# A decoder layer with mixture of experts on one core: weight pieces singly behind causal masks, two more experts converted on VectorE, the router's first pass earlier, output terms between row scores

## The chip, the cores and the metric

The kernel runs on one core of a Trainium2 chip. The metric is the device time of one execution, in microseconds; it was 795.59 us as the median of three runs (793.62 to 797.11). The profile comes from a further execution, which took 791.7 us with a span of 789.9 us from its first to its last instruction.

## The reference

The layer takes `x` (4 batches of 512 tokens of width 512) and a context (4 x 512 x 128). It computes:

```python
x = x + attention(layernorm(x))            # 16 heads of 32, 4 key/value heads, causal, rotary positions, biases
x = x + xattn(ctx, layernorm(x))           # 0.6 * sigmoid(si[:, None] + sj[None, :] + b) + 0.4 * layernorm(x)
x = x + ffn(layernorm(x))                  # 8 experts, the best two of each token, and one shared expert
# ffn: w = top2(softmax(h @ gate.T)), normalised to sum 1
#      sum over experts of w_e * (silu(h @ w1_e[:, :352]) * (h @ w1_e[:, 352:])) @ w2_e, plus shared(h)
```

All of it is in float32; the kernel gets close to that with 16-bit high and low parts of weights and activations and three matrix products for each (high x high, low x high, high x low).

## The kernel before

Every engine has its own instruction stream, written in program order, and semaphores join them. The work falls into four parts.

*Setup* (to about 62 us): projection of batch 0, its rotary embedding, the first row scores.

*Four batches of attention*. Within batch b TensorE runs `attend(b)`: 32 transposed score blocks u (`transposed_scores`, L1669), two for each of 16 (head group c, key tile j); ScalarE takes the exponential of each (`exps`, L923), GpSimd masks its diagonal block (`select`, L697), and TensorE multiplies by the values (`products`, L1655). Between these stand `row_scores` of later head groups (L1632, L1634), whose maxima VectorE takes (`row_maxima`, L1181, and the column of negated maxima, L1187 and L1189); TensorE turns these columns (L1622), ScalarE copies them (`negmax`, L911), SyncE moves them by DMA, and only then can the transposed scores of that head group be computed. When `attend(b)` is over comes the *transition*: the projection of batch b+1 (L1573, L1588), `rotate` on VectorE (L1147 to L1161), SyncE's loads of the stacked keys and queries, the output projection of batch b (`output`, L1698: four row tiles t, each of three parts), added by `add_output` (L1211), and the first 20 row scores of batch b+1 (ROWS 0 to 19, of which number 13 is the L1622 turn of head group 0).

*The shared expert* over 16 tiles of 128 tokens, after the last batch (about 408 to 538 us). Each tile i is `up` (L1763, 24 matmuls), silu on ScalarE (L1048), the gated product on VectorE (L1478), a turn (L1774), the high part on ScalarE (L1041), the low part on VectorE (L1483), `down` (L1784) and a copy on ScalarE (L1059); GpSimd adds the tile to `out` by an accumulating DMA (L768). Beside it run the last layer norms of batch 3 (`x2_post`, `form_x3`, `x3_stat`, `newton`, `form_h3`), the DMA transposes of its rows (L639), the router, in two passes (tiles 0 to 7 and 8 to 15: `best_two`, `weigh_pairs`, `rank_pairs`, `place_pairs`, with GpSimd's 16 scatters for each pass, L774), and the conversion of expert weights.

*The routed experts*: 39 tiles of 128 pairs, about 5.9 us each (538 to 776 us).

*Weights*. Nine sets of weights (0 is the shared expert, 1 to 8 the routed ones) go in float32 through one buffer, `stage`. By one way a set is converted in halves: ScalarE takes the high part (`high_part`, L941), scales the stage (`scale_stage`, L967), and GpSimd subtracts (`low_part`, L712: 8 instructions in a row for the first half, then 4 for the second), after which GpSimd loads the next set (L704). Sets 0 to 4 go that way: one at the end of each batch, and set 4 in the shared stage. By the other way a set is three pieces: ScalarE takes the high part (`high_piece`, L961), VectorE the low part in one instruction (`low_piece`, L1268), and SyncE loads the piece after next but one (`load_piece`, L569, which waits until the buffer's last piece is through). Sets 5, 8, 6, 7 (`LATE`) go that way, 12 pieces, all in the shared stage; tables say beside which tile each piece stands. The last two pieces are loaded behind the wait for the router's scatters, and TensorE begins the routed experts only when all are through.

## Time and profile before

| what | value |
|---|---|
| median of the runs | 795.59 us |
| the profiled execution | 791.7 us, span 789.9 us |
| TensorE busy with matmuls | 676.9 us (86%) |
| VectorE, ScalarE, GpSimd busy | 451.2, 319.7, 333.8 us |
| mean granted clock of TensorE | 0.925 of full speed |
| share of the chain that ended last | TensorE 47%, VectorE 22%, SyncE's queue 8% |

A busy share is an average over all parts. What a part is worth is read from the waits in it: a timeline row gives an instruction's start and length, and in brackets how long its engine had been idle before it and what ended that. A granted clock of 1.00 is 2.4 GHz, 0.50 is 1.2 GHz.

### The profile page before, as it was taken

The page shows a single profiled execution, that of the slowest core. Times are in us where ns is not written, and L with a number is a line of the kernel's source. Part 1 is how long each engine was busy: PE and PEld are TensorE (multiplying, and loading weights), DVE is VectorE, ACT ScalarE, POOL GpSimd, SP SyncE. Part 2 cuts the span into 40 slices and gives each one's busy share as a digit, 9 for nine tenths or more (in the row PEclk, how much of TensorE's full clock was granted, in tenths as well). Part 3 has the DMA queues.
Part 4 walks back from the last instruction along what each step waited for, and adds up shares of the span by engine and source line. Part 5 has one row for each costly group of instructions (what it writes and reads, how often), then busy time and mean ns, then how long its engine had stood idle before and what let it go on. Part 6 is the DMA issues. An engine that isn't in the chain of part 4 may idle for free.

```text
span 789.9 us, 13891 instructions
## 1 busy us (share of the span) xinstructions
PE 676.9 (86%) x4632; PEld 357.6 (45%) x4633; DVE 451.2 (57%) x987; ACT 319.7 (40%) x489; POOL 333.8 (42%) x427
## 2 busy tenths in 40 slices
PE   2779998798987989698887589859999999999993
PEld 2324444243442444333444345535555556566561
DVE  6887586788987989967877747622111111111110
ACT  3125734258244671456585435512222222222221
POOL 2023532335233451524634575842454445445332
PEclk9959999699995999969999789979999999999997
DMA  8223153402634034449137499889899888988833
GB/s 278 80 78 116 55 116 84 136 2 66 165 97 144 26 109 80 122 157 191 56 85 201 141 162 152 138 168 156 132 129 122 137 134 129 134 140 124 131 54 40
DMA packets 110435, 94.15 MB, mean 119 GB/s; under 512 B 70768, under 2 KB 85104, under 8 KB 110384
## 3 DMA queue, kind: packets, MB, share of 16 engines
q1 hardware_dynamic: 92080, 50.26, 30.5%
q0 software_dynamic: 17056, 42.25, 28.4%
q10 hardware_dynamic: 1248, 0.98, 0.5%
q8 instruction: 30, 0.49, 0.3%
q14 instruction: 21, 0.17, 0.1%
HBM read 43.31 MB, written 23.53 MB: 85 GB/s over the span
## 4 chain that ended last, share of the span: by engine, by line
PE 47%; DVE 22%; SPq 8%; ACT 7%; DMA 6%; issue 5%; POOL 4%; ACTq 1%; POOLq 0%; DVEq 0%
PE ps L1763 19%; PE ps L1784 11%; DVE W L1181 7%; PE ps L1655 5%; SPq L497 3%; PE ps L1632 3%; PE ps L1669 3%; SPq L503 3%; POOL metad L774 2%; PE ps L1774 2%; DMA arena<-arena 2%; DMA W<-arena 1%; DVE W L1187 1%; ACT W L841 1%; PE ps L1634 1%
## 5 line engine op out<-in xcount | busy, mean ns | idle before, releaser
L1763 PE MATMUL ps<-W,arena 128*128 (+1 forms) x1032 | 161.5, 313 | 1.7 <-issue 1.5
L1784 PE MATMUL ps<-W,arena 128*128 (+3 forms) x495 | 121.6, 392 | 14.4 <-DVE arena L1483 14.4
L1181 DVE TENSOR_REDUCE W<-ps 128x1 f32<-128x384 f32 (+3 forms) x176 | 106.8, 637 | 39.2 <-PE ps L1634 38.3
L1763 PEld LDWEIGHTS ps<-W,arena 128*128 128x128 f16 x1032 | 100.5, 97 | 53.4 <-issue 4.6
L1478 DVE SCALAR_TENSOR_TENSOR arena<-ps,arena 128x352 f32<-128x352 f32 x55 | 28.8, 524 | 130.4 <-ACT arena L1048 127.3
L697 POOL TENSOR_SCALAR_AFFINE_SELECT W<-W 128x256 f32<-128x256 f32 x128 | 55.7, 443 | 112.1 <-ACT W L923 111.0
L923 ACT ACTIVATE W<-ps 128x1024 f32<-128x1024 f32 (+3 forms) x128 | 83.1, 705 | 40.7 <-PE ps L1669 40.0
L1655 PE MATMUL ps<-W 128*32 128x128 f32 (+3 forms) x1024 | 85.8, 454 | 10.4 <-DVE arena L1195 6.1
L1632 PE MATMUL ps<-arena,W 96*128 96x128 f16 (+3 forms) x256 | 74.0, 352 | 17.3 <-DVE W L1181 9.3
L712 POOL TENSOR_TENSOR W<-stage,W 128x352 f16<-128x352 f32 (+1 forms) x60 | 50.5, 891 | 84.9 <-ACT stage L967 84.8
L1784 PEld LDWEIGHTS ps<-W,arena 128*128 128x128 f16 (+1 forms) x495 | 48.7, 100 | 69.8 <-DVE arena L1483 14.7
L1483 DVE TENSOR_TENSOR arena<-ps,arena 128x384 f16<-128x384 f32 x55 | 30.6, 557 | 83.7 <-ACT arena L1041 83.6
L1048 ACT ACTIVATE arena<-ps 128x352 f32<-128x352 f32 x55 | 25.5, 463 | 127.7 <-PE ps L1763 127.7
L797 POOL DMA_INDIRECT out<-arena x39 | 61.9, 1588 | 22.8 <-DMA out<-arena 14.8
L1041 ACT ACTIVATE arena<-ps 128x384 f16<-128x384 f32 x55 | 26.8, 488 | 85.5 <-PE ps L1774 85.5
L1573 PE MATMUL ps<-W 128*128 128x512 f16 x240 | 54.0, 380 | 2.9 <-DVE arena L1150 1.9
L1669 PE MATMUL ps<-W,arena 98*128 98x512 f16 (+3 forms) x256 | 52.4, 325 | 3.8 <-DMA W<-arena 2.9
L1632 PEld LDWEIGHTS ps<-arena,W 96*128 96x128 f16 x256 | 23.2, 105 | 65.8 <-DVE W L1181 45.1
L1634 PE MATMUL ps<-W 128*128 128x128 bf16 (+2 forms) x176 | 49.4, 281 | 0.0
L1655 PEld LDWEIGHTS ps<-W 128*32 128x32 f32 x1024 | 27.6, 111 | 46.7 <-issue 26.5
L788 POOL COPY arena<-arena 128x1 f32<-128x1 f32 x39 | 7.1, 183 | 98.0 <-ACT arena L1094 98.0
L1763 PE MATMUL ps<-W 128*128 128x352 f16 x288 | 47.0, 322 | 1.0 <-DVE W L1211 1.0
(170 smaller groups left out, 955.7 us busy)
## 6 DMA issues: line engine op xcount, KB each, us to landing
stage<-in_w POOLq DMA_DIRECT2D x6, 1408.0 KB, 7.1
W<-W SPq DMA_DIRECT2D x84, 64.0 KB, 2.0
W<-in_x SPq DMA_DIRECT2D x5, 1024.0 KB, 5.4
stage<-in_w POOLq DMA_DIRECT2D x6, 768.0 KB, 5.6
out<-arena SPq DMA_DIRECT2D x17, 256.0 KB, 2.0
stage<-in_w SPq DMA_DIRECT2D x6, 704.0 KB, 12.6
out<-arena POOLq DMA_DIRECT2D x16, 256.0 KB, 6.9
arena<-in_x SPq DMA_DIRECT2D x3, 1024.0 KB, 5.7
```

What stands on the lines that cost most here:

```text
L697: pool.affine_select(out=blk, in_=blk, compare_op=ALU.is_ge, fill=0.0, base=0, pattern=[[0, 2], [1, P]], channel_multiplier=-1).then_inc(m ...
L712: ins = pool.tensor_tensor(w_cols(s * WN, dst + n + at, n // LOW_CUTS[h]), stage[:, o + at:o + at + n // LOW_CUTS[h]], w_cols(s * WN, dst ...
L797: pool.indirect_dma_start(out[:, :], token_of(i), y_buffer(y_slot(j)), None, compute_op=ALU.add)\
L923: a.activation(pT[:, u % 4, :, 0:n], ps[:, 2 * (u % 2):2 * (u % 2) + 2, 0:n], ACT.Exp, scale=SC)\
L1181: v.tensor_reduce(m[:, g, t, h:h + n], ps[:, 7 - i % 2, 0:n * w].rearrange("p (h w) -> p h w", h=n), AX.X, ALU.max).then_inc(m_ok, 1)
L1573: ins = pe.matmul(ps[:, PROJ_BANK[k], :], wpart[:, kc, c * P:(c + 1) * P], xpart[:, kc, :], start=(n == 0), stop=(n == 3 * KC - 1))
L1632: pe.matmul(ps[:, bank, j * w:(j + 1) * w], Qst[0:96, REP * g + h + j, t * P:(t + 1) * P], Kst[0:96, g, 0:w], start=(j == 0), stop=False)
L1634: ins = pe.matmul(ps[:, bank, 0:n * w].rearrange("p (h w) -> p h w", h=n)[:, :, t * P:w], identb, mk.unsqueeze(1).to_broadcast([P, n, P]), ...
L1655: ins = pe.matmul(ps[r * DK:(r + 1) * DK, bank, P * j:T], left, pT[:, (2 * q + r // 2) % 4, r % 2, 0:n], start=(j == 0), stop=(j == NT - 1 ...
L1669: ins = pe.matmul(ps[:, 2 * (u % 2) + i, 0:T - P * j], Kst[0:98, c, P * j:P * (j + 1)], Qst[0:98, REP * c + 2 * r2 + i, P * j:T], start=Tr ...
L1763: ins = pe.matmul(ps[:, 1 + 2 * k + g, 0:FF], src[:, xpart + c, :], w_cols(off, part * W1N + c * 2 * FF + g * FF, FF), start=(n == 0), sto ...
L1784: ins = pe.matmul(ps[:, DN_BANK[k], :], left[0:r, k, c, :], w_cols(off, 2 * W1N + part * W2N + c * D, D, r), start=(n == 0), stop=(n == 8))
```

## The change

- GpSimd's twelve `low_part` instructions of a set no longer stand in a row at a batch's end. `low_cut` puts each singly behind one causal mask of the next batch (u = 2 to 13, head groups 0 and 1).
- Sets 3 and 4 leave that way and join `LATE`: 18 pieces instead of 12. The first stands at the end of batch 3, the other 17 beside the tiles of the shared stage.
- In the last batch the chain of batch 2's layer norms (`x2_post`, `form_x3`, `x3_stat`, `x3_post`, `form_h3`, now with `split_h3` apart, and `low_rows`) stands within `attend(3)`. The router's first pass is complete before the shared stage, so its 16 scatters come ahead of it; its buffers are moved in memory for that.
- In the last batch ScalarE does the affine part of `form_x3` (`combine_last`).
- In the transitions the output projection's parts stand one behind each three row scores.

```diff
-LATE = [5, 8, 6, 7]
+LATE = [3, 4, 5, 8, 6, 7]
-BESIDE_OUT = (range(0), range(0, 3), range(3, 6), range(6, LEAD))
+BESIDE_OUT = [range(3 * i, 3 * i + 3) for i in range(6)] + [range(18, LEAD)]
-SCATTERED = (((0, 1), (2, 3), (4, 5), (6, 7)), ((8, 9), (10, 11, 12), (13, 14, 15)))
-EARLY_UNIT = {6: 1, 11: 7}
+SCATTERED = (((0, 1, 2, 3, 4), (5,), (6,), (7,)), ((8, 9), (10, 11, 12), (13, 14, 15)))
+EARLY_UNIT = {6: 5, 11: 11, 12: 13, 13: 15}
...
             store_h3(B - 2)
+            load_piece(3)
...
+            load_piece(4)
             store_x3(B - 1)
+            load_piece(5)
...
-            for u in range(3, n_units - 2):
+            for u in range(6, n_units - 2):
                 load_piece(u)
...
                                        pattern=[[0, 2], [1, P]], channel_multiplier=-1).then_inc(mask_ok, 1)
+                    if has(b, -1) and 2 <= u < 2 + sum(LOW_CUTS):
+                        low_cut(b - 1, u - 2)
...
+            def low_cut(s, k):
+                h, i = (0, k) if k < LOW_CUTS[0] else (1, k - LOW_CUTS[0])
                 o, dst, n, _ = halves[h]
+                w = n // LOW_CUTS[h]
+                if i == 0:
+                    pool.wait_ge(wst_ok, s * 2 + (h + 1))
+                ins = pool.tensor_tensor(w_cols(s * WN, dst + n + i * w, w), stage[:, o + i * w:o + (i + 1) * w],
+                                         w_cols(s * WN, dst + i * w, w), ALU.subtract)
+                if i == LOW_CUTS[h] - 1:
+                    ins.then_inc(wlo_ok, 1)
+                    pool.wait_ge(wlo_ok, s * 2 + (h + 1))
+                    load_half(s + 1, h)
...
-                for h in range(2):
-                    low_part(b, h)
...
+            def combine_last(t):
+                a.wait_ge(ch_x2ln, 2 * B)
+                a.activation(xr_last[:, t, :], xr_last[:, t, :], ACT.Identity, bias=lnB[:, t:t + 1],
+                             scale=lnA[:, t:t + 1]).then_inc(aff_ok, 1)
...
                     high_rows(b + 1, 1)
+                else:
+                    form_h3(b - 1)
                 exps(b, 3, 4, 6)
...
+                else:
+                    split_h3(b - 1)
                 exps(b, 3, 6, 8)
...
-                if i == 1:
-                    high_part(B, 0)
-                if i == 2:
-                    scale_stage(B, 0)
-                    high_part(B, 1)
+                if i == 1:
+                    for t in range(NT):
+                        combine_last(t)
```

The places where instructions move, as they stand in the programs.

GpSimd, from the end of batch 0 into batch 1, before (L690 is the bias, L697 the masks, L712 the low parts, L704 the loads):

```order
L690 DMA arena<-W 128x4x512
L712 TENSOR_TENSOR W<-stage,W 128x352 x8
L704 DMA stage<-in_w 128x4x704
L712 TENSOR_TENSOR W<-stage,W 128x384 x4
L704 DMA stage<-in_w 128x3x512
L697 AFFINE_SELECT W<-W 128x2x128 x12
```

The same place now (L702 the masks, L721 the low parts):

```order
L695 DMA arena<-W 128x4x512
L702 AFFINE_SELECT W<-W 128x2x128 x3
L721 TENSOR_TENSOR W<-stage,W 128x352
L702 AFFINE_SELECT W<-W 128x2x128
L721 TENSOR_TENSOR W<-stage,W 128x352
L702 AFFINE_SELECT W<-W 128x2x128
```

The runs of 8 and 4 are gone from the batch's end, and each of the twelve stands behind one mask.

TensorE, in the transition to batch 3, before (L1605 and L1607 the context, L1698 the output projection, L1632 and L1634 the row scores):

```order
L1605 MATMUL ps<-W 128x1 x4
L1607 MATMUL ps<-W 128x512
L1698 MATMUL ps<-W 128x512 x16
L1632 MATMUL ps<-arena,W 128x128 x4
L1634 MATMUL ps<-W 128x512
L1632 MATMUL ps<-arena,W 128x256 x2
L1634 MATMUL ps<-W 128x2x128
L1632 MATMUL ps<-arena,W 128x256 x2
L1634 MATMUL ps<-W 128x2x128
L1698 MATMUL ps<-W 128x512 x4
```

The same place now (L1632 and L1634 the context, L1725 the output projection, L1659 and L1661 the row scores):

```order
L1632 MATMUL ps<-W 128x1 x4
L1634 MATMUL ps<-W 128x512
L1725 MATMUL ps<-W 128x512 x12
L1659 MATMUL ps<-arena,W 128x128 x4
L1661 MATMUL ps<-W 128x512
L1659 MATMUL ps<-arena,W 128x256 x2
L1661 MATMUL ps<-W 128x2x128
L1659 MATMUL ps<-arena,W 128x256 x2
L1661 MATMUL ps<-W 128x2x128
L1725 MATMUL ps<-W 128x512 x4
```

Before, six of the twelve parts stood ahead of this piece, four in its L1698 x16, and two within the row scores; now three stand ahead of it, three in its L1725 x12, and six within the row scores.

ScalarE, from the last copy of batch 3's attention to the first silu of the shared stage, before (L880 the copied context sums, L895 and L899 `form_h3`, L905 the router's exponential, L941 and L967 set 3):

```order
L880 ACTIVATE W<-ps 128x512
L895 ACTIVATE arena<-arena,W 128x512 x4
L899 ACTIVATE arena<-arena 128x512 x4
L905 ACTIVATE W<-W 128x64
L941 ACTIVATE W<-stage 128x2816
L967 ACTIVATE stage<-stage 128x2816
L941 ACTIVATE W<-stage 128x1536
L967 ACTIVATE stage<-stage 128x1536
```

The last part of batch 3 on ScalarE now (L935 the exponentials, L900 and L906 the former L895 and L899, L975 a piece):

```order
L935 ACTIVATE W<-ps 128x2x384 x2
L900 ACTIVATE arena<-arena,W 128x512 x4
L935 ACTIVATE W<-ps 128x2x256 x2
L906 ACTIVATE arena<-arena 128x512 x4
L935 ACTIVATE W<-ps 128x2x128 x2
L946 ACTIVATE W<-arena 128x512
L942 ACTIVATE arena<-ps 128x512
L946 ACTIVATE W<-arena 128x512
L885 ACTIVATE W<-ps 128x512
L917 ACTIVATE W<-W 128x64
L975 ACTIVATE W<-stage 128x1408
```

The eight instructions of `form_h3` and `split_h3` moved in between the last exponentials, and one piece stands where set 3's two halves were.

## Rows read from the trace of the kernel before

**Rows 1.** The page: span, and the low parts' group in its part 5.
```profile
span 789.9 us, 13891 instructions
...
L712 POOL TENSOR_TENSOR W<-stage,W 128x352 f16<-128x352 f32 (+1 forms) x60 | 50.5, 891 | 84.9 <-ACT stage L967 84.8
```
**Rows 2.** Windows: busy PE, PEld, DVE, ACT, POOL, then PEclk, DMA share, GB/s.
```profile
421.00:460.00 39.00, 30.21 (x186) 17.61 (x187) 28.39 (x72) 19.62 (x26) 17.80 (x22) 0.82 0.61 155
460.00:500.00 40.00, 33.83 (x218) 19.65 (x217) 26.33 (x92) 18.79 (x25) 28.31 (x27) 0.91 1.10 152
500.00:538.00 38.00, 29.42 (x169) 17.14 (x168) 13.12 (x14) 12.23 (x19) 21.02 (x21) 0.87 0.83 153
```
**Rows 3.** Timeline of POOL at the second transition.
```profile
229.15 6.51 POOL L712 TENSOR_TENSOR W<-stage,W 128x352 f16<-128x352 f32 x8 [23.02 <-ACT stage L967]
...
236.77 3.51 POOL L712 TENSOR_TENSOR W<-stage,W 128x384 f16<-128x384 f32 x4
```
**Rows 4.** Timeline of DVE: the column of maxima at the three transitions.
```profile
140.72 3.04 DVE L1187 TENSOR_SCALAR W<-W 128x16 f16<-128x16 f32 x1
...
236.71 3.61 DVE L1187 TENSOR_SCALAR W<-W 128x16 f16<-128x16 f32 x1
...
332.08 4.08 DVE L1189 SCALAR_TENSOR_TENSOR W<-W 128x16 f16<-128x16 f32 x1
```
**Rows 5.** Timeline of PE at the setup's end and at the second transition.
```profile
53.22 0.59 PE L1622 MATMUL ps<-W 128*8 128x128 f16 x4 [2.76 <-DVE W L1181]
...
65.86 1.50 PE L1655 MATMUL ps<-W 128*32 128x384 f32 x16
...
231.99 1.02 PE L1698 MATMUL ps<-W 128*128 128x512 f16 x4
...
241.19 0.59 PE L1622 MATMUL ps<-W 128*8 128x128 f16 x4 [3.95 <-DVE W L1181]
...
256.95 1.50 PE L1655 MATMUL ps<-W 128*32 128x384 f32 x16
```
**Rows 6.** A window behind the second transition, columns as in rows 2.
```profile
242.00:258.00 16.00, 14.98 (x80) 5.53 (x78) 11.02 (x20) 10.29 (x16) 3.16 (x6) 0.59 0.35 115
```
**Rows 7.** Timeline of DVE in the shared stage: two steps of `newton`.
```profile
415.19 4.20 DVE L1112 TENSOR_TENSOR W<-W 128x4 f32<-128x4 f32 x1
...
440.71 3.71 DVE L1113 TENSOR_TENSOR W<-W 128x4 f32<-128x4 f32 x1
```
**Rows 8.** Timeline of PE: the shared stage's start and its four long pauses.
```profile
408.35 3.74 PE L1763 MATMUL ps<-W 128*128 128x352 f16 x24 [1.02 <-DVE W L1211]
...
421.62 3.47 PE L1784 MATMUL ps<-W,arena 128*128 128x512 f16 x9 [3.99 <-DVE arena L1483]
...
445.32 0.90 PE L1774 MATMUL ps<-ident,arena 128*128 128x128 f32 x3 [8.18 <-DVE arena L1478]
...
468.24 0.38 PE L1713 MATMUL ps<-arena 128*128 128x16 f16 x8 [3.64 <-DMA arena<-arena]
...
530.11 4.02 PE L1784 MATMUL ps<-W,arena 128*128 128x512 f16 x9 [7.96 <-DVE arena L1483]
```
**Rows 9.** Waits on PE's weight loads for GpSimd's masks, whole span.
```profile
PEld ps L1655 <- POOL W L697: 16.7, 20, 1.6
```
**Rows 10.** Timeline of ACT: `form_h3` in the last batch.
```profile
397.93 2.93 ACT L895 ACTIVATE arena<-arena,W 128x512 f32<-128x512 f32 x4 [3.39 <-DVE W L1256]
400.76 2.17 ACT L899 ACTIVATE arena<-arena 128x512 f16<-128x512 f32 x4
```
**Rows 11.** Timeline of POOL: the second pass's first and last scatter.
```profile
489.30 1.01 POOL L774 DMA_INDIRECT metad<-arena  x1 [5.59 <-DVE arena L1339]
...
513.41 1.53 POOL L774 DMA_INDIRECT metad<-arena  x1 [0.30 <-issue]
```
**Rows 12.** Timeline of ACT, last piece, and DMA issues of the pieces (count, KB, us to landing).
```profile
534.87 1.48 ACT L961 ACTIVATE W<-stage 128x1536 f16<-128x1536 f32 x1 [5.73 <-DMA stage<-in_w]
...
stage<-in_w SPq DMA_DIRECT2D x6, 704.0 KB, 12.6
```

208 lines of the change are left out of this document (107 added, 101 removed).

## The prediction

> **What bounds the kernel now.** I read the page first. Its span is 789.9 us [rows 1]; the execution took 791.7 us, so 1.8 us lie around the span, and the median of the runs (795.59) is 3.9 us above this execution. I sum against 791.7 and add 3.9 at the end. The chain of waits goes mostly through TensorE, so the question is where TensorE stands still or runs slowly, and the windows and its timeline tell that. There are two such places.
>
> The first is the transition between batches. In the timeline of TensorE the turn of head group 0's maxima (L1622) begins after 3.95 us of idle time [rows 5]. It waits for VectorE, and the row of VectorE there is an instruction on 16 elements for each partition that lasts 3.61 us; it is the same at the other two transitions, 3.04 and 4.08 us [rows 4]. For 16 elements that can only be a wait, and no work. Beside it GpSimd runs four low parts in a row, from 236.77 us for 3.51 us, and the two begin and end together [rows 3, 4]. The instruction that stalls works from SBUF to SBUF, not from PSUM like the maxima. The pause costs twice: behind it TensorE has a granted clock of 0.59 over 16 us [rows 6], which is a stretch at 1.2 GHz and then one at 2.4.
>
> The second is the shared stage. It begins at 408.35 us and TensorE has four pauses in it, 3.99, 8.18, 3.64 and 7.96 us [rows 8], 23.8 us together, each followed by slow matmuls: `down` takes 3.47 us and 4.02 us behind two of them. Two steps of `newton` on four elements take 4.20 and 3.71 us [rows 7], again with GpSimd's low parts (sets 3 and 4) beside them, and the first two pauses follow from these. The third waits for the DMA transposes of the last rows. The fourth has another source: ScalarE waits for the last pieces, the very last until 534.87 us [rows 12], and their loads stand behind the router's second pass of scatters, from 489.30 to 513.41 us [rows 11].
>
> **The change part by part.**
>
> *Low parts singly (the transitions).* In the three transitions the stall of the small instruction goes: 3.04 + 3.61 + 4.08 = 10.7 us [rows 4]. The clock comes on top. From the turn L1622 to the products of the second key tile it takes 256.95 - 241.19 = 15.8 us behind a transition, and 65.86 - 53.22 = 12.6 us behind the setup, where the same work starts slow too but ScalarE has no `form_h3` in it [rows 5]. So the clock is worth between 0 and, if the 0.59 of 16 us became 1.00 and all of it were matmul, 16 x 0.41 = 6.6 us [rows 6]. I take 4 us, beyond the 3.2 us between the two rows because the faster of them is itself slow in part. What is late next is the negated maxima's DMA and the row scores around it.
>
> *Output terms between row scores.* Ahead of the row scores stand six of the twelve parts instead of ten; four instead of two lie between the first row scores and the turn L1622, and two instead of none behind it, ahead of the transposed scores. A part is four matmuls, 1.02 us [rows 5]. Two extra before the turn and two behind it are 4 us at most; the row scores wait for VectorE's maxima between banks, so much of it fits in. Bounds 0 and 4 us for each transition; I take 1.3 us. Each transition then gives 3.6 + 4 - 1.3 = 6.3 us, three of them 19 us. The moved parts also keep TensorE busy where it waited, which is why I think that the high clock holds.
>
> *The price of the single low parts.* Three batches now have twelve each in `attend`. One takes 0.891 us in the mean [rows 1]. If all of them were on the path that is 3 x 12 x 0.891 = 32 us; if all are hidden, 0. For head groups 0 and 1 TensorE has row scores between the blocks, and over the whole span its weight loads wait for masks only 16.7 us in 20 waits [rows 9], so a mask that comes some tenths later mostly costs nothing. VectorE can be held up by one low part, though no longer by four or eight. I take 1.5 us for each batch, 4.5 us, nearest to the hidden end because those two head groups are the ones with other work.
>
> The Trainium skill, "SBUF — State Buffer", in its section on the two separate sides, says that VectorE and GpSimd share a port pair under an exclusive lock, which one instruction holds from its start to its end. By that rule the stall should end with the first low part, after 0.9 us, and undoing the run of four would give only that; this case's rows disagree, since 3.51 us of low parts go with 3.61 us of stall. I go by the rows; what the rule would give is the last of the rivals.
>
> *Layer norms of batch 2 within `attend(3)`.* ScalarE gets 2.93 + 2.17 = 5.1 us [rows 10] between the last exponentials, and VectorE gets `form_x3`, statistics and two `newton`s earlier. Bounds: 0, and 5.1 us of ScalarE plus about as much of VectorE, 10 us. In the other batches ScalarE does similar work at that place (the next batch's rows). I take 4.5 us as a loss. The cover of the old place goes too: it lay beside the output projection, which takes TensorE 12 x 1.02 = 12.2 us [rows 5] either way, so nothing comes back there.
>
> *The shared stage.* The runs of low parts for sets 3 and 4 are gone, and with them the pauses of 3.99 and 8.18 us and the slow `down` behind them. With the work that remains (four affine steps, `form_h3`, the same count of statistics) I let the first rows run without a pause and get the transposes of the last rows at about 51 us from the stage's start, against 468.24 - 408.35 = 59.9 us before [rows 8]: a gain of up to 9 us. Then the router's second pass, its scatters (24.1 us [rows 11]), the loads and the last piece follow as before. But there are now twelve pieces to load behind those transposes instead of nine, each 12.6 us from issue to landing [rows 12] in three buffers, and the DMA engines' share was 0.61, 1.10 and 0.83 in the three windows [rows 2]. Three pieces for each 12.6 us and about 3 us of conversion are 5.2 us a piece, 62 us for twelve, which ends near 51 + 62 = 113 us and so just ahead of the last pieces (before: 534.87 - 408.35 = 126.5 us). In their favour: the first pass's sixteen scatters leave the crowded stretch, and the weight volume from here on is the same five sets. ScalarE, which works in order, also stands before a piece that has not landed. So I credit 6 us of the 9; bounds are -8 us (each piece 1 us later than needed) and +22 us (nearly all of the four pauses gone).
>
> Sum: 791.7 - 19 + 4.5 + 4.5 - 6 = 775.7 us for an execution like the profiled one; with 3.9 us, 779.6 us. I say 779. The routed experts do not change: same tiles, same order.
>
> **The rivals.**
>
> *Only the batches gain.* The pieces' loads bound the shared stage: it ends when it ended before, counted from its start, or a few us later. For it: a DMA share of 1.10 in the middle window [rows 2], twelve loads behind one wait. Against it: the first third of the stage had a share of 0.61. Time: 795.6 - 19 + 9 + 2 = 787.6 us.
>
> *The shared stage gains far more.* With no stalls on VectorE and early scatters, the last pieces come 15 to 20 us sooner. For it: 23.8 us of pauses. Against it: the scatters of the second pass and the loads behind them are a chain that the change leaves as it is. Time: 795.6 - 10 - 18 = 767.6 us.
>
> *Slower: the low parts sit on the path of the masks.* Place: head groups 0 and 1 of batches 1 to 3. Each low part delays the next mask or a VectorE instruction for its whole length: 3 x 12 x 0.891 = 32.1 us. All gains together are 19 + 6 = 25 us, the other loss is 4.5 us, so the time is 795.6 - 25 + 4.5 + 32.1 = 807.2 us. It turns into a loss from 20.5 us on, when some 64% of the low parts' length shows. For it: masks are waited for already [rows 9], and small SBUF instructions of VectorE stand in those groups too. Against it: TensorE's other work there. The Trainium skill, "Perfetto Trace Analysis", in "Optimizing Scalar/DVE Operations", warns that work given to GpSimd may not help since the two share a read port; the stalls in rows 4 and 7 agree that they collide.
>
> *It does not do what it says: the clock.* TensorE pauses elsewhere in the transition (now behind the projection of the values, as one output term less stands there), the clock falls there, and the 4 us do not come; the stalls alone go. Time: 795.6 - 19 + 12 + 9 - 6 = 791.6 us.
>
> *The stall is not the low parts' length.* The small instruction is let in after one low part, and the rest of the 3.6 us has another source that stays. Then the transitions give up 3 x 0.9 = 2.7 us of stall, not 10.7. For it speaks nothing in the rows; against it, rows 3 and 4 end together, and rows 7 repeat it with the same lengths. Time: 779.6 + 8 = 787.6 us. This is the case in which the exclusive lock that the Trainium skill describes in "SBUF — State Buffer" were held for one instruction only.
>
> **How the numbers follow.** The forecast, 779 us with a range of its own of 772 to 784, has a chance of 0.50. The greater gain has 0.16, the batches alone 0.16, the clock 0.08, the stall with another source 0.02, slower 0.08. A measurement of this kernel can't tell less than about 0.5% from no change, 4 us: faster is below 791.6, slower above 799.6. Faster takes the forecast, the greater gain, nearly all of the batches alone and of the other source, and half of the clock's case: 0.84. Slower takes 0.07, and 0.09 is left for the same. The range for 8 in 10 goes from 764 to 794: it leaves out the slower case and the far end of the greater gain.
>
> **What would show it.** In the changed profile: at the transitions VectorE's column instruction (now L1204) under 1 us and TensorE's turn (L1649) after less than 1 us of idle; a granted clock of 1.00 in the 16 us behind it; waits of L1682 for L702 not much above 16.7 us in total; the shared stage's start some 10 us earlier; no pause of 4 or 8 us in its first 40 us; the last piece about 120 us behind the stage's start. The prediction is wrong if the clock stays at 0.50 behind the transitions, if head groups 0 and 1 take several us longer in batches 1 to 3 than in batch 0, or if ScalarE stands before unlanded pieces from the seventh on, for longer than the 5.73 us before the last one [rows 12].

## The result: 807.14 us where 796.35 us stood before

The changed kernel takes 807.14 us (median of four runs, 804.21 to 809.62); the kernel before took 796.35 us in the same comparison (four runs, 793.62 to 800.78). The ratio is 1.0129 with an interval from 1.007 to 1.0187, so the change made the kernel slower. The forecast was 779 us, with a range up to 794: it had the wrong sign. Ratios in this document leave out the executions of the slower state, and one profile, that of the single low parts alone, is of such an execution (806.22 us). The profiled execution of the changed kernel has a span of 804.9 us, 15.0 us longer than the one in [rows 1].

The page of the changed kernel: span, busy time of each engine, and the granted clock in 40 slices.

```profile
span 804.9 us, 13873 instructions
...
PE 673.6 (84%) x4632; PEld 359.4 (45%) x4633; DVE 440.5 (55%) x989; ACT 314.6 (39%) x491; POOL 311.4 (39%) x399
...
PEclk9958999999999998996889789988999999999997
```

VectorE is busy 10.7 us less than before (440.5 against 451.2) and GpSimd 22.4 us less (311.4 against 333.8), and yet the span grew. So the busy times don't tell where the time went. The stretches between fixed points of TensorE's timeline do. All numbers are us of the two profiled spans:

| stretch | before | after | difference |
|---|---|---|---|
| setup and batch 0, to the start of batch 1's keys projection | 103.92 | 106.09 | +2.2 |
| to batch 2's keys projection | 95.67 | 90.21 | -5.5 |
| to batch 3's keys projection | 95.82 | 93.49 | -2.3 |
| from there to the turn of head group 0 | 41.4 | 39.9 | -1.5 |
| that turn to the context of batch 3 (`attend(3)`) | 54.8 | 73.9 | +19.1 |
| context to the shared stage's start | 16.7 | 17.7 | +0.9 |
| shared stage, to the first routed row tile | 132.6 | 134.9 | +2.3 |
| routed experts and end | 248.9 | 248.7 | -0.2 |

Up to the turn of batch 3 the batches gained 9.3 us, the shared stage gained nothing, and `attend(3)` lost 19 us. That one stretch decides the sign.

**The transition after.** Timeline of VectorE, then of TensorE, at the second transition of the changed kernel, with a window of 16 us behind the turn (columns as in [rows 2]). The rows answer to [rows 4], [rows 5] and [rows 6].

```profile
234.98 0.17 DVE L1204 TENSOR_SCALAR W<-W 128x16 f16<-128x16 f32 x1
```

```profile
216.80 1.51 PE L1615 MATMUL ps<-W 128*128 128x128 f16 x24 [2.72 <-DVE arena L1167]
...
224.58 0.39 PE L1659 MATMUL ps<-arena,W 96*128 96x128 f16 x4 [1.87 <-DMA W<-W]
...
236.15 0.39 PE L1649 MATMUL ps<-W 128*8 128x128 f16 x4
...
250.30 1.50 PE L1682 MATMUL ps<-W 128*32 128x384 f32 x16
```

```profile
236.00:252.00 16.00, 12.76 (x97) 5.69 (x96) 13.41 (x23) 10.48 (x16) 5.10 (x9) 1.00 0.16 54
```

The column of maxima takes 0.17 us instead of 3.61, the turn comes without a pause, and the granted clock behind it is 1.00 (2.4 GHz) instead of 0.59. From the turn to the products of the second key tile it takes 14.15 us instead of 15.8; at the first and third transition it is 12.2 and 14.2 instead of 16.5 and 15.6. But two pauses ahead of the turn are new or longer: 2.72 us in the values projection, where VectorE now does `x3_post` before `values` and one output term less stands on TensorE as cover, and 1.87 us (1.27 before) ahead of the row scores.

**`attend(3)` after.** Timeline of VectorE in the last batch of the changed kernel. L1124 to L1131 are `newton`, L1198 the row maxima, L1258 `form_x3`.

```profile
357.99 0.84 DVE L1126 TENSOR_SCALAR W<-W 128x4 f32<-128x4 f32 x1
358.87 1.18 DVE L1127 TENSOR_SCALAR W<-W 128x4 int32<-128x4 int32 x1
...
362.32 1.29 DVE L1198 TENSOR_REDUCE W<-ps 128x4 f32<-128x512 f32 x2
...
371.28 1.64 DVE L1258 TENSOR_SCALAR arena<-arena,W 128x512 f32<-128x512 f32 x1
...
381.56 1.15 DVE L1124 TENSOR_SCALAR W<-W 128x4 f32<-128x4 f32 x1
```

The timeline of GpSimd beside the first two of these rows:

```profile
357.89 0.91 POOL L721 TENSOR_TENSOR W<-stage,W 128x384 f16<-128x384 f32 x1
358.76 1.25 POOL L686 TENSOR_TENSOR arena<-arena 128x512 f32<-128x512 f32 x1
```

And TensorE's pauses there, with the window of the whole stretch from batch 3's keys projection to its context (two views of the same kernel):

```profile
350.99 1.02 PE L1696 MATMUL ps<-W,arena 98*128 98x512 f16 x4 [3.14 <-DMA W<-arena]
363.07 0.59 PE L1649 MATMUL ps<-W 128*8 128x128 f16 x4 [4.55 <-DVE W L1198]
...
374.18 0.39 PE L1659 MATMUL ps<-arena,W 96*128 96x512 f16 x1 [1.45 <-DVE W L1198]
...
380.31 3.64 PE L1682 MATMUL ps<-W 128*32 128x512 f32 x16 [2.67 <-DVE arena L1212]
...
396.68 0.29 PE L1696 MATMUL ps<-W,arena 98*128 98x128 f16 x2 [1.23 <-ACT W L935]
...
400.83 1.08 PE L1682 MATMUL ps<-W 128*32 128x128 f32 x16 [2.13 <-POOL W L702]
```

```profile
290.00:404.00 114.00, 88.71 (x681) 41.47 (x679) 86.08 (x191) 52.08 (x76) 40.59 (x67) 0.86 0.50 114
```

Sixteen instructions on four elements stand in VectorE's order from 357.48 to 362.3 us, and the row maxima that TensorE waits for stand behind them: 4.55 us of pause. The work is small, 4.8 us in a stage where VectorE is busy 86 of 114 us; its place is what costs. Two of the sixteen take 0.84 and 1.18 us, begin beside a single low part and the GpSimd instruction behind it, and end with them; the same lines take 0.17 us in the second `newton`, from 382.95 us. Behind the pause of 2.67 us TensorE is slow (`L1682` in 3.64 us for sixteen matmuls, which take 1.92 us at the high clock), and the mean clock of the stretch is 0.86 against 0.91 before. The pause of 3.14 us for the DMA of the negated maxima isn't the norms' doing: it stays when they are put back (3.42 us in the first run below).

**The shared stage after.** Timelines of SyncE's queue and of ScalarE. L571 loads a weight piece (the first row is piece 4), L549 stores batch 3's x3 rows, L900 is `form_h3`, L975 the conversion of a piece.

```profile
436.54 0.38 SPq L571 DMA_DIRECT2D stage<-in_w  x1
437.61 4.32 SPq L549 DMA_DIRECT2D out<-arena  x4
...
453.79 2.92 ACT L900 ACTIVATE arena<-arena,W 128x512 f32<-128x512 f32 x4 [9.28 <-DMA out<-arena]
...
541.50 1.38 ACT L975 ACTIVATE W<-stage 128x1408 f16<-128x1408 f32 x1 [14.84 <-DMA stage<-in_w]
...
547.60 1.48 ACT L975 ACTIVATE W<-stage 128x1536 f16<-128x1536 f32 x1 [3.50 <-DMA stage<-in_w]
```

TensorE's two long pauses in it, of the changed kernel:

```profile
462.48 4.02 PE L1822 MATMUL ps<-W,arena 128*128 128x512 f16 x9 [11.14 <-DVE arena L1518]
...
545.06 4.02 PE L1822 MATMUL ps<-W,arena 128*128 128x512 f16 x9 [12.50 <-DVE arena L1518]
```

The pauses of 3.99 and 8.18 us [rows 8] are gone, and one of 11.14 us has come: ScalarE works in order and stands 9.28 us before `form_h3`, which may only overwrite the x3 rows once their stores have read them. Between 425 and 460 us such a store takes 10.0 us from issue to landing (median of four; 2.2 us in the kernel before, three stores). TensorE's router products of the last rows end 56.6 us behind the stage's start, before 60.3. The last piece is converted 126.4 us behind the stage's start; before it was 126.5.

### The profile page after: what moved, and what is told of

Read it like the earlier page. It is cut to its first block and busy times, and to the rows that moved or that the text cites. A ratio compares the mean times of both kernels' runs of the same rounds, so it can differ in the third digit from the quotient of the medians.

```text
span 804.9 us, 13873 instructions
## 1 busy us (share of the span) xinstructions
PE 673.6 (84%) x4632; PEld 359.4 (45%) x4633; DVE 440.5 (55%) x989; ACT 314.6 (39%) x491; POOL 311.4 (39%) x399
## 5 line engine op out<-in xcount | busy, mean ns | idle before, releaser
L1198 DVE TENSOR_REDUCE W<-ps 128x1 f32<-128x384 f32 (+3 forms) x176 | 107.4, 636 | 35.2 <-PE ps L1661 34.2
L702 POOL TENSOR_SCALAR_AFFINE_SELECT W<-W 128x256 f32<-128x256 f32 x128 | 54.2, 429 | 176.7 <-ACT W L935 175.9
L935 ACT ACTIVATE W<-ps 128x1024 f32<-128x1024 f32 (+3 forms) x128 | 83.2, 705 | 43.9 <-PE ps L1696 43.6
L1682 PE MATMUL ps<-W 128*32 128x128 f32 (+3 forms) x1024 | 86.8, 458 | 14.4 <-DVE arena L1212 8.2
L1659 PE MATMUL ps<-arena,W 96*128 96x128 f16 (+3 forms) x256 | 69.2, 335 | 25.9 <-DVE W L1198 16.5
L1600 PE MATMUL ps<-W 128*128 128x512 f16 x240 | 54.0, 380 | 2.7 <-DVE arena L1167 1.9
L1288 DVE SCALAR_TENSOR_TENSOR W<-stage,W 128x1408 f16<-128x1408 f32 (+1 forms) x18 | 30.0, 1666 | 45.0 <-ACT W L975 45.0
L1659 PEld LDWEIGHTS ps<-arena,W 96*128 96x128 f16 x256 | 22.6, 102 | 68.4 <-DVE W L1198 44.9
L784 POOL DMA_INDIRECT metad<-W x32 | 39.2, 1224 | 30.2 <-DVE W L1357 21.1
L1682 PEld LDWEIGHTS ps<-W 128*32 128x32 f32 x1024 | 28.0, 113 | 51.0 <-issue 29.3
L1725 PE MATMUL ps<-W 128*128 128x512 f16 x192 | 49.3, 402 | 0.0
L794 POOL DMA_INDIRECT arena<-h16d,arena x39 | 40.7, 1043 | 18.3 <-issue 18.3
```

What stands on the lines that cost most here:

```text
L702: pool.affine_select(out=blk, in_=blk, compare_op=ALU.is_ge, fill=0.0, base=0, pattern=[[0, 2], [1, P]], channel_multiplier=-1).then_inc(m ...
L794: pool.indirect_dma_start(gx[:, i % AHEAD, :], None, h16d[:, :], token_of(i)).then_inc(gx_in[i % AHEAD], 16)
L935: a.activation(pT[:, u % 4, :, 0:n], ps[:, 2 * (u % 2):2 * (u % 2) + 2, 0:n], ACT.Exp, scale=SC)\
L1198: v.tensor_reduce(m[:, g, t, h:h + n], ps[:, 7 - i % 2, 0:n * w].rearrange("p (h w) -> p h w", h=n), AX.X, ALU.max).then_inc(m_ok, 1)
L1600: ins = pe.matmul(ps[:, PROJ_BANK[k], :], wpart[:, kc, c * P:(c + 1) * P], xpart[:, kc, :], start=(n == 0), stop=(n == 3 * KC - 1))
L1659: pe.matmul(ps[:, bank, j * w:(j + 1) * w], Qst[0:96, REP * g + h + j, t * P:(t + 1) * P], Kst[0:96, g, 0:w], start=(j == 0), stop=False)
```

## The experiments

Ratios are to the kernel before on the same chip, with 95% intervals. The first runs undo one part of the change each. Each was timed beside runs of the kernel before of its own (medians from 793.2 to 801.8 us), so it is compared with the changed kernel's 1.0129 by ratios, and two stretches that are compared are of single executions. The edits are shown in part: `...` marks what is left out, and the comments in them are mine.

**Norms back.** The layer norms of batch 2 stand behind `attend(3)` again, on both engines.

```diff
-                    if not has(b, 1) and 6 <= i - LEAD - 12 < 10:
-                        form_x3(b - 1, i - LEAD - 12 - 6)
 ...
-                    form_h3(b - 1)          # ahead of exps(b, 3, 4, 6)
 ...
-                    split_h3(b - 1)         # ahead of exps(b, 3, 6, 8)
 ...
+                    form_h3(b - 1)          # behind copy_sj(b)
+                    split_h3(b - 1)
```

> The changed kernel, but batch 2's layer norms in the last batch stand where they stood before (x2_stat in head group 2, newton and form_x3 behind it, x3_stat and x3_post after the attention, form_h3, split_h3 and low_rows beside the output projection). Theory A (in attend(3) these instructions of VectorE and ScalarE delay row maxima and exponentials): the stretch from the projection of batch 3 to the context matmuls goes back from 113.8 us to about 94 us, some 19 us less, and the execution comes to about 788 to 792 us against 807. Rival B (the single low parts in that batch collide with VectorE and lengthen it): the stretch stays above 108 us and the time above 803 us. Rival C (the row moves of SyncE and the DMA of the maxima, late in both): no change in that stretch either.

Measured: 802.11 us, ratio 1.0007 (0.9966 to 1.0047). The stretch from batch 3's keys projection to its context is 96.9 us; it is 113.8 in the changed kernel and 96.2 before. Its window:

```profile
291.00:388.00 97.00, 80.27 (x687) 39.20 (x676) 77.45 (x164) 47.16 (x68) 40.60 (x66) 0.95 0.55 128
```

Almost the whole loss of the changed kernel goes with this part, by ratio and in the stretch. TensorE's 687 matmuls in the window keep it busy for 80.3 us at a clock of 0.95, against 88.7 us for 681 in the changed kernel: about half of the 17 us is slower matmuls and half is idle time. The stretch varies between executions, though. The same order of the norms stands in two later runs and takes 100.6 and 102.1 us; the order of the changed kernel stands in two others and takes 112.8 and 113.1. So the norms cost 10.7 to 16.9 us, whichever two of these are compared. The time that I expected, 788 to 792 us, didn't come (1.0007 of 796.35 us is 796.9). Part of the gain was given back elsewhere: context to shared stage took 22.3 us instead of 17.7, and the shared stage 137.1 instead of 134.9. I had changed the order of VectorE's tail there.

**Only ScalarE's share back** (`form_h3`, `split_h3`, and the low rows behind them, which can't come earlier than these); VectorE's share stays between the row maxima.

```diff
-                    form_h3(b - 1)          # ahead of exps(b, 3, 4, 6)
 ...
-                    split_h3(b - 1)         # ahead of exps(b, 3, 6, 8)
 ...
+                    form_h3(b - 1)          # behind copy_sj(b)
+                    split_h3(b - 1)
```

> The changed kernel, with only ScalarE's part of the last layer norm (form_h3, split_h3) and the low rows behind it put back after attend(3); VectorE's statistics, newton and form_x3 stay between the row maxima. From the start of batch 3's keys projection to its context the changed kernel takes 113.8 us, the kernel before 96.2, and the run with both engines' parts put back 96.9. Theory A (VectorE's work delays the row maxima, which TensorE waits for; most of the loss is there): this run stays at 105 to 112 us, and the whole at 802 to 807. Theory B (ScalarE's 5 us between the exponentials are the main thing, since all exponentials behind them move): 97 to 102 us, and the whole near 795.

Measured: 804.22 us, ratio 1.0154 (1.0126 to 1.0182), and 107.9 us for the stretch. Its TensorE timeline keeps the pauses before the row maxima:

```profile
362.77 0.59 PE L1646 MATMUL ps<-W 128*8 128x128 f16 x4 [5.11 <-DVE W L1196]
...
379.98 3.65 PE L1679 MATMUL ps<-W 128*32 128x512 f32 x16 [2.66 <-DVE arena L1210]
```

By these executions VectorE's share costs 107.9 - 96.9 = 11.0 us and ScalarE's 113.8 - 107.9 = 5.9 us. With the other executions of the same orders, VectorE's is 5.8 to 11.0 us and ScalarE's 4.9 to 5.9. Theory A holds as far as VectorE has the larger share in most pairs; its size is open. The ratio shows no gain of this run over the changed kernel (1.0154 beside 1.0129): context to shared stage took 21.4 us here, 3.7 more.

**Low parts in runs again**, in the changed kernel.

```diff
-                    if has(b, -1) and 2 <= u < 2 + sum(LOW_CUTS):
-                        low_cut(b - 1, u - 2)
 ...
                 if has(b, 1):
                     add_bias(b)
+                    for k in range(sum(LOW_CUTS)):
+                        low_cut(b, k)
```

> The changed kernel, but GpSimd's twelve low parts of sets 0 to 2 stand in a row at their batch's end again. Theory A (singles gain at the transitions: the stalls of 3.0 to 4.1 us and the slow clock behind them; they cost little within attend): VectorE's column instruction lasts 3 to 4 us again in three transitions, each transition is 4 to 6 us longer, and the time is 812 to 822 us. Rival B (singles cost in attend as much as the runs cost at the transitions): attend(1) to attend(3) get shorter by 3 us or more each and the time is 800 to 808 us.

Measured: 815.53 us, ratio 1.0148 (1.0064 to 1.0233); the intervals overlap with the changed kernel's 1.0129. The 812 to 822 us expected were reckoned from 796 us for the kernel before; beside this run it took 801.8, so the ratio shows almost no loss against the changed kernel. GpSimd's run is back at every transition, VectorE's stall in full at the second (one view for each engine):

```profile
237.79 3.51 POOL L719 TENSOR_TENSOR W<-stage,W 128x384 f16<-128x384 f32 x4
```

```profile
237.65 3.69 DVE L1204 TENSOR_SCALAR W<-W 128x16 f16<-128x16 f32 x1
```

At the first transition the column takes 0.26 us and at the third 1.69. From batch 1's keys projection to the turn of head group 0 of batch 3 it takes 230.5 us, in the changed kernel 223.6, before 232.9. In these profiles the single low parts are worth 6.9 of the 9.3 us, and the rest of the change at most 2.4; the runs' times don't confirm it.

**Output terms back** to the places they had before (two behind the keys projection, only the last in parts between the row scores).

```diff
-BESIDE_OUT = [range(3 * i, 3 * i + 3) for i in range(6)] + [range(18, LEAD)]
+BESIDE_OUT = (range(0), range(0, 3), range(3, 6), range(6, LEAD))
 ...
-                    if b >= 1 and k == 3:
+                    if b >= 1 and k >= 3:
                         for part in range(3):
-                            output(b - 1, 0, part)
+                            output(b - 1, k - 3, part)
```

> The changed kernel, with the output projection's terms where they stood before: two of them behind the keys projection, and the last in three parts between the row scores. Single low parts stay. Theory A (the gain of the transitions comes from the single low parts alone, and the output terms between row scores only lengthen the way to the turn of the maxima): the three transitions are as short as now or up to 2 us shorter each, and the run is 0 to 5 us faster than the changed kernel's 807. Theory B (the moved terms cover waits and keep the clock up): the pause before the row scores of about 2 to 3 us becomes longer, the clock falls behind the turn, and the run is 3 to 8 us slower.

Measured: 803.24 us, ratio 1.0149 (1.0116 to 1.0182), against the changed kernel's 1.0129. The batches take 90.6 and 92.9 us (90.2 and 93.5 with the terms moved). The pause of 2.72 us in the values projection is gone. The moved terms are worth nothing either way in time, but the clock goes with them. The second transition of this run and of the one with the single low parts alone (below), each a window of 16 us about 0.8 us behind the turn, columns as in [rows 2]:

```profile
233.50:249.50 16.00, 14.68 (x81) 5.72 (x80) 12.60 (x21) 10.28 (x16) 5.14 (x9) 0.65 0.16 52
```

```profile
237.00:253.00 16.00, 14.99 (x83) 5.72 (x81) 12.73 (x21) 10.04 (x16) 5.12 (x9) 0.68 0.20 65
```

VectorE's stall is gone in both, and TensorE waits some 0.5 us or less before the turn, yet the clock stays low. Over the three transitions, in windows of 16 us that begin 0.8 us behind each turn:

| kernel | low parts | output terms | granted clock behind the three turns |
|---|---|---|---|
| before | in runs | as before | 0.56, 0.59, 0.60 |
| changed | singly | moved | 1.00, 1.00, 1.00 |
| runs back | in runs | moved | 1.00, 0.84, 1.00 |
| outputs back | singly | as before | 0.79, 0.65, 0.89 |
| single low parts alone | singly | as before | 0.68, 0.68, 0.79 |

In the other runs with the moved terms it is 1.00 at every transition but one (0.79); in those without them it is 0.68 to 0.89 at all but one (1.00). From the turn to the products of the second key tile the three transitions of this run take 42.5 us together and the changed kernel's 40.5, so the higher clock gave 2.0 us there; up to the turn of batch 3 the changed kernel is 2.3 us slower (223.6 against 221.3).

**Stores ahead of piece 4** in SyncE's order.

```diff
-            load_piece(4)
             store_x3(B - 1)
+            load_piece(4)
             load_piece(5)
```

> The changed kernel, but SyncE issues the stores of batch 3's x3 rows ahead of piece 4's load, not behind it. Theory A (form_h3 of batch 3 waits 9.3 us for these stores because they are queued behind the 704 KB load, and the router's second pass follows from it): that wait goes below 3 us, TensorE's pause of 11.1 us at the fifth tile shrinks to some 3 us, and the last piece lands 5 to 8 us sooner after the stage's start than the 126 us of now: time 799 to 803 us. Rival B (the stage is bound by the loads of the twelve later pieces and the scatters' chain anyway): the pause shrinks, the stage's length from its start to the first routed tile stays within 2 us of 135 us, time 805 to 808 us.

Measured: 806.08 us, ratio 1.0067 (1.0029 to 1.0106); the changed kernel has 1.0129, with overlapping intervals. ScalarE's wait before `form_h3` is 6.77 us instead of 9.28, the pause behind it 8.64 instead of 11.14, and the stage 132.9 us instead of 134.9. The order of the two explains a quarter of the wait (theory A expected it below 3 us), and the time is rival B's. What makes the stores themselves slow wasn't tried: one still takes 11.1 us from issue to landing. A candidate from the change itself is that the router's first sixteen scatters now start between 421.3 and 464.2 us, beside these stores, where before the first started at 456.4.

**Single low parts alone**, in the kernel before, for sets 0 to 2.

```diff
                                        pattern=[[0, 2], [1, P]], channel_multiplier=-1).then_inc(mask_ok, 1)
+                    if has(b, -1) and 2 <= u < 2 + sum(LOW_CUTS):
+                        low_cut(b - 1, u - 2)
 ...
-                for h in range(2):
-                    low_part(b, h)
+                if not has(b, 1):
+                    for h in range(2):
+                        low_part(b, h)
```

> The kernel before with one part of the change alone: the low parts of sets 0 to 2 singly behind the masks of the next batch. Sets 3 and 4 still go in runs. Theory A: three stalls and their slow clock go, 4 to 6 us each, less 1 us a batch for the singles within attend: 781 to 787 us against 796. Rival B (singles cost as much as they gain): 793 to 799 us.

Measured: 796.42 us, ratio 0.9915 (0.987 to 0.996), faster than before, and between the two theories (0.9915 of 796.35 us is 789.6). The part is good by itself. Its profile is of the 806.22 us execution, so its stretches carry less: from batch 1's keys projection to the turn of batch 3 it takes 221.4 us, 11.5 less than before (232.9), and from there to the context of batch 3 63.6 us, 8.8 more than before (54.8).

**A wait between low parts**, in the kernel before: the runs keep their place and number.

```diff
-                for at in range(0, n, n // LOW_CUTS[h]):
+                for k, at in enumerate(range(0, n, n // LOW_CUTS[h])):
+                    if k:
+                        lc["n"] += 1
+                        ins.then_inc(cut_ok, 1)
+                        pool.wait_ge(cut_ok, lc["n"])
                     ins = pool.tensor_tensor(
```

> The kernel before, where each of GpSimd's low parts waits for a semaphore that the one ahead of it raises; they stand in the same place and are as many. Theory A (VectorE is let in only when GpSimd stands idle for longer than a semaphore takes, so the whole run locks it out): the small VectorE instruction at the transitions still takes 3 to 4 us, no change of time. Theory B (VectorE is let in at any boundary at which GpSimd has to wait): it takes about 0.9 us or less, TensorE's pause before the turn of the maxima goes from 3.95 us to 1.3 or less, and the run is 5 to 15 us faster than before, like the one with single low parts behind the masks (0.9915).

Measured: 786.16 us, ratio 0.9914 (0.9884 to 0.9944). In the shared stage, GpSimd's run of four and VectorE's `newton` beside it:

```profile
412.60 3.92 POOL L719 TENSOR_TENSOR W<-stage,W 128x384 f16<-128x384 f32 x4
```

```profile
411.94 1.62 DVE L1120 TENSOR_TENSOR W<-W 128x4 f32<-128x4 f32 x1
413.59 0.16 DVE L1121 SCALAR_TENSOR_TENSOR W<-W 128x4 f32<-128x4 f32 x1
413.79 0.76 DVE L1119 TENSOR_TENSOR W<-W 128x4 f32<-128x4 f32 x1
414.58 0.16 DVE L1120 TENSOR_TENSOR W<-W 128x4 f32<-128x4 f32 x1
414.78 0.76 DVE L1121 SCALAR_TENSOR_TENSOR W<-W 128x4 f32<-128x4 f32 x1
```

Without the waits one step took 4.20 us beside the same run [rows 7]. With them, VectorE loses about 0.6 us at each low part, and two of its instructions get through for each. Theory B holds: what shut VectorE out was four low parts back to back. At the transitions the column takes 1.58, 0.17 and 0.30 us. The waits lengthen the run only from 3.52 to 3.92 us. They alone give as much as the single placing.

This run also tells what the shared stage's first pauses are worth. They shrink from 3.99 and 8.18 us to 3.31 and 3.72, and yet the stage takes 132.8 us, before 132.6: the pause before the last pieces' tile grew from 7.96 to 11.80 us. While the last pieces come when they come, a shorter pause ahead of them gives nothing.

**Norms back, better tail** (output terms before the low piece and the ranks, stores first), and then also the **memset first**: VectorE's `memset` of a PSUM bank, on which the shared stage's first matmul depends, stands ahead of the low piece, ranks and places.

```diff
-                    low_piece(0)
-                    rank_pairs(0)
-                    place_pairs(0)
 ...
             v.memset(ps[96:P, 5, 2 * P:3 * P], 0.0).then_inc(g_ok, 1)
             for t in range(NT):
                 ins = x2_stat(B - 1, t)
             x2_aggr(B - 1, ins)
+            low_piece(0)
+            rank_pairs(0)
+            place_pairs(0)
```

> The changed kernel with the layer norms of batch 2 put back behind attend(3), the last output terms added by VectorE before it does the low piece, the ranks and the places, and the stores of batch 3's rows issued ahead of pieces 4 and 5. Theory A (of the 22.3 us from batch 3's context to the shared stage in the run with the norms back, some 5 are VectorE's order, and the stores behind piece 4 cost the stage 2 us): the shared stage starts 16.5 to 18 us behind the context, and the run is 4 to 8 us faster than that one's 802, 794 to 798. Theory B (the low piece and the ranks are late instead, and the same time goes in the shared stage): 800 to 803.

> The run with the norms of batch 2 put back and the output terms added early, and now the low piece, the ranks and the places stand behind VectorE's memset of the PSUM bank and behind the statistics of batch 3, at the head of the shared stage. In the run without this the first matmul of the shared stage began 5.68 us behind the last output term, 0.1 us after that memset. Theory A (the memset, last in VectorE's order, is what the stage's start waits for): the pause falls to about 1 us, the stage starts 17 us behind batch 3's context instead of 22, the ratio to the kernel before goes from 1.004 to about 0.999 or below. Theory B (the pause has another source, since the trace names none): it stays at 5 to 6 us, ratio 1.004.

Measured: 796.33 us, ratio 1.004 (1.0014 to 1.0066), and 797.15 us, 0.9989 (0.996 to 1.0018). In the first the shared stage starts 22.0 us behind the context, not 16.5 to 18, so the order of the output terms wasn't what held the start up. The second one's start of the shared stage and a pause behind it:

```profile
407.83 3.74 PE L1791 MATMUL ps<-W 128*128 128x352 f16 x24 [1.02 <-DVE W L1226]
...
415.72 0.90 PE L1802 MATMUL ps<-ident,arena 128*128 128x128 f32 x3 [4.15 <-DVE arena L1500]
```

The pause at the start fell from 5.68 us, which the profile had put down to "issue", to 1.02: it was the memset, and the stage starts 17.6 us behind the context. But 4.15 us appear 8 us later, before VectorE's next result, and from the context to the first routed tile it is 154.0 us instead of 151.2. The ratios lie too close to decide; in the profile the work moved its wait along.

**Waits instead of single low parts**, on top of the last one.

```diff
-                    if has(b, -1) and 2 <= u < 2 + sum(LOW_CUTS):
-                        low_cut(b - 1, u - 2)
 ...
+                    for k in range(sum(LOW_CUTS)):
+                        low_cut(b, k)
 ...
+                if i < LOW_CUTS[h] - 1:
+                    lc["n"] += 1
+                    ins.then_inc(cut_ok, 1)
+                    pool.wait_ge(cut_ok, lc["n"])
```

> The kernel of the run with the memset first, but with the low parts in runs behind the values' low parts, as before the change, and each waits for the one ahead of it. Theory A (a wait between low parts is all that the singly placed ones gave): as fast as that run within 3 us, VectorE's small instruction at the transitions below 1 us. Theory B (the place matters: twelve low parts between the row maxima and the turn still take VectorE some tenths each, and the next set's load starts earlier): the stretches of batches 1 and 2 are 1 to 2 us longer or shorter each, 3 to 5 us in all.

Measured: 794.4 us, ratio 0.9962 (0.9936 to 0.9988), beside 0.9989 on the same chip. Batches 1 and 2 take 91.1 and 93.3 us in one and 90.9 and 93.3 in the other. Theory A; the intervals of the two ratios overlap.

**Last two pieces early**, in the changed kernel. SyncE had their loads behind its waits for the second router pass and the tables. ScalarE still waits with piece 16 for the scatters, whose source it overwrites.

```diff
-            for u in range(6, n_units - 2):
+            for u in range(6, n_units):
                 load_piece(u)
 ...
-                load_piece(n_units - 2 + half)
 ...
+                if u == 16:
+                    a.wait_ge(sc_out[1], 32 * (TT - 2 * NT))
```

> The changed kernel, where SyncE issues the loads of the last two weight pieces (16 and 17) right behind piece 15's, ahead of its waits for the router's second pass and of the tables' loads. ScalarE still converts piece 16 only when the second pass's scatters have read their source, since the piece lies on it. In the changed kernel the scatters end at about 530 us, piece 16 is issued at 536.97, converted at 541.50, and the last one is converted from 547.60, 126.4 us behind the stage's start. Theory A (the second pass and the loads ordered behind it end the stage, the twelve pieces themselves would be there earlier): piece 16 is converted from 532 to 535 and the last by 537, the stage is 6 to 11 us shorter (124 to 129 us instead of 134.9), and the whole 798 to 802 us where the changed kernel has 807. Theory B (the volume of twelve pieces in three buffers ends it): the two pieces land no earlier than 3 us before, the stage stays at 132 to 135.

Measured: 802.15 us, ratio 1.0102 (1.0064 to 1.0139). ScalarE's timeline:

```profile
533.44 1.38 ACT L976 ACTIVATE W<-stage 128x1408 f16<-128x1408 f32 x1 [7.57 <-DMA metad<-W]
535.91 1.49 ACT L976 ACTIVATE W<-stage 128x1536 f16<-128x1536 f32 x1
```

The last piece is there 114.4 us behind the stage's start instead of 126.4, and the stage takes 126.6 us instead of 134.9. The volume of twelve pieces was not the limit: both wait for the second pass, not for their loads. Theory A holds for the stage. The ratio's interval overlaps with the changed kernel's 1.0129, so of the stage's 8.3 us the times confirm no more than that the run isn't slower.

**The best of it.** The kernel before with single low parts in the batches and waits in the runs that remain, and then also with the last pieces early (there the scatters' source lies elsewhere, so no wait is added).

```diff
+                    if has(b, -1) and 2 <= u < 2 + sum(LOW_CUTS):
+                        low_cut(b - 1, u - 2)
 ...
+                    if k:
+                        lc["n"] += 1
+                        ins.then_inc(cut_ok, 1)
+                        pool.wait_ge(cut_ok, lc["n"])
 ...
-            for u in range(3, n_units - 2):
+            for u in range(3, n_units):
```

> The kernel before with the low parts of sets 1 to 3 singly behind the masks and with a semaphore wait between the low parts in the runs that remain (the first set and the two in the shared stage). Singly alone gave 0.9915, the waits alone 0.9914. Theory A (both cure the same stall at the transitions, and only the waits cure the shared stage's): 0.986 to 0.990, the first two pauses of the shared stage below 3 us each. Theory B (the pauses of the shared stage are taken up by the chain of loads behind it): 0.991 to 0.993, the shared stage still 131 to 134 us.

> The kernel before with single low parts in the batches, a wait between the low parts that remain in runs, and the last two pieces' loads issued right behind the others. In the run without the last of these the shared stage's last pause was 11.44 us and the stage took 133.9 us. Theory A (loads ordered behind the second pass end the stage): the last pause falls to 5 us or less, the stage takes 124 to 128 us, and the ratio to the kernel before is 5 to 10 us (0.6 to 1.2%) below that run's. Theory B (something else of the second pass, as the gathers of the first routed rows, ends it at nearly the same time): the pause stays at 8 us or more.

Measured: 790.38 us, ratio 0.978 (0.9738 to 0.9821), and 785.38 us, ratio 0.9867 (0.9819 to 0.9915). The first kernel's seven runs lie apart, three at 779 to 781 us and four at 790 to 796, so its 0.978 isn't firm; by the medians of all runs both are 0.990. Both beat the kernel before, and which is better these runs don't tell. In the profile the last pieces do what they did above: the shared stage takes 123.2 us instead of 133.9, as theory A had it. The first two pauses had stayed above 3 us in the kernel with the waits (3.18 and 3.72), and its stage was no shorter than before. In the faster stage a pause of 8 us remains at the end, as theory B had it:

```profile
528.81 1.65 PE L1786 MATMUL ps<-W,arena 128*128 x5 [8.18 <-issue]
```

The profile names no releaser. Ahead of it stand the routed rows' tables (loaded from 513.4 us), their first gather (520.0) and the first transpose (523.4), which is what I take it to wait for; no run tested it.

## Why the prediction was wrong, point by point

- **Layer norms of batch 2: this step failed.** I put them at 4.5 us, bounds 0 and 10. They cost 16.9 us (113.8 against 96.9), and 10.7 in the pair that lies closest: beyond the upper bound either way. The working added up the moved instructions (5.1 us of ScalarE and as much of VectorE) and asked how much of that shows. What counts is what stands behind them in an engine's order: a row maximum held up by 4.8 us holds up the turn of the maxima, the DMA of the negated maxima, the transposed scores and the exponentials, and TensorE then runs for a while at the low clock. I had counted that second price for a stall at the transitions and left it out here, where it is about half of the loss. The term for ScalarE was about right in size (5.1 us as the bound, 4.9 to 5.9 measured); the one for VectorE, "about as much", was too small (5.8 to 11.0), and I had then taken less than half of both together. The comparison with the other batches ("ScalarE does similar work at that place") covered only ScalarE.
- **Low parts singly: the stall right, the clock wrong.** The stall fell from 3.61 to 0.17 us as forecast. The three transitions with the single parts' price were to give 19 - 4.5 = 14.5 us up to the end of the batches; up to the turn of batch 3 they gave 9.3 in the changed kernel and 11.5 alone. The step that failed is the clock, 4 us each "on top" of the stall: with the stall gone and the output terms where they were, the clock behind the turn stayed at 0.65 to 0.89, and with waits between low parts at 0.68, where each of the first two batches gained 3.7 and 3.3 us, about the stall itself. The moved output terms raised it to 1.00, which was worth 2.0 us over three transitions and was paid back elsewhere.
- **What the batches gained, `attend(3)` partly took back.** The sum had no term for this. From head group 0's turn to the context it took 54.8 us before; in the runs with the norms not within it and shorter transitions it took 56.9 to 63.6 (58.7 with the norms back, 59.4 with the waits). In the run with the waits a pause of 4.01 us stands there for the negated maxima's DMA, where 1.95 us had been the longest; what that DMA collides with wasn't tried.
- **Output terms:** counted as a loss of 1.3 us each inside that sum, measured as nothing. That they would keep TensorE busy where it waited, and so hold the high clock, was right: with them the clock is 1.00 even at two transitions of the run with the low parts in runs. But they uncover the values projection (2.72 us), and the clock's gain was spent.
- **Single low parts on the masks' path:** this rival's time, 807.2 us, is the measured one, but its mechanism is refuted. The weight loads wait for masks 18.2 us in 24 waits, before 16.7 in 20 [rows 9], and the single parts alone made the kernel faster. What is left of it is the two slow `newton` instructions beside single GpSimd instructions in `attend(3)`, 2.0 us together. A right number from a wrong rival is luck and proves nothing.
- **Shared stage: -6 forecast, +2.3 measured.** The pauses from GpSimd's runs went, as forecast, but in the run with waits the two shrank from 12.2 to 7.0 us together without any gain for the stage. The step "I let the first rows run without a pause" failed too: `form_h3` waits for the stores of its rows, for a quarter of it because a load stands ahead of them on SyncE's queue, for the rest because they land late, which stays open. Of the 9 us that the last rows' transposes were to come sooner, 3.7 came (56.6 us against 60.3). And the end of the stage was not the twelve pieces, whose sum I had near 113 us (at 12.6 us a landing; in the changed kernel a piece of 704 KB took 5.4 us, median of ten), but two loads that SyncE orders behind the second router pass. I had read the row of the last piece [rows 12] and that its load stands behind the scatters [rows 11], yet credited 6 us for an earlier start of that chain; the rival in which only the batches gain had this right. The chain's first scatter came 80.2 us behind the stage's start, before 80.9, and the last 107.9 us, before 105.1.
- **The lock between VectorE and GpSimd.** The Trainium skill, "SBUF — State Buffer", in its section on the two separate sides, describes a lock that one instruction holds. I set that aside for the rows, in which VectorE lost the length of four. The run with waits shows that both fit: with a gap between GpSimd's instructions VectorE gets in after one, and without a gap it loses the whole run.

## What to carry to other kernels

Work moved onto an engine that works in order costs not its own length but what stands behind it: before moving instructions between others, find the first one behind them that another engine waits for, and look whether the matmuls behind the pause slow down too. Where GpSimd runs several SBUF instructions back to back beside small VectorE ones, a semaphore wait between them can be tried first; here it gave as much as moving them did. And test the parts of a change singly: this one held a part worth nearly 1% and a part that cost more. A clock that rises together with a stall's end need not rise because of it; here another part of the change had raised it.

## What the runs showed of the hardware

A semaphore wait between GpSimd's low parts costs about 0.1 us each (3.92 us for four instead of 3.52) and cuts VectorE's longest stall beside them from 4.20 to 1.62 us, most of them to 0.76. A pause that the profile puts down to "issue" can be a wait for another engine after all: the 5.68 us before the shared stage vanished when VectorE's memset, 0.17 us long and last in its order, was moved ahead. A high granted clock need not shorten the work: behind the transitions a clock of 1.00 instead of 0.65 to 0.89 gave 2.0 us over three of them, and the batches weren't shorter for it.
